# Tile 3's base two steps later, y of tile 0 first, the last tile in halves, and slots 4 to 9 in one run

## The edit

- The bases and parts of tile 1 and of tile 3 are prepared at later steps, as is tile 1's fold; the turning of tile 4 comes two steps later too.
- ScalarE writes y of tile 0 before it rounds the rows of tile 1; the relu for the sum of tile 0 comes after that rounding.
- Layer 1 of the last tile is done as twenty steps of 256 columns, each half with its own accumulator, eviction and sum.
- Slots 4 to 6 and 7 to 9 of a tile came in two runs of four DMAs each; they come in one run of four, which waits until slot 9's buffer is free. Rows on either side are 12 KB for a tile of 512 columns, instead of 6.

```
-RUNS = [(1, 4), (4, 7), (7, 10)]
+RUNS = [(1, 4), (4, 10)]
...
-LAST_ORDER = [(1, i) for i in range(S1)]
+LAST_ORDER = [(1, i) for i in range(2 * S1)]
...
-PREPARE = {1: ((0, -1), (0, -1), (0, 3)), 2: ((1, 2), (1, 4), (1, 5)), 3: ((2, 1), (2, 2), (2, 3)),
-           4: ((2, 10), None, None), 5: ((3, 9), None, None), 6: ((4, 6), None, None)}
+PREPARE = {1: ((0, -1), (0, 3), (0, 5)), 2: ((1, 2), (1, 4), (1, 5)), 3: ((2, 3), (2, 4), (2, 5)),
+           4: ((2, 12), None, None), 5: ((3, 9), None, None), 6: ((4, 6), None, None)}
...
-FOLD_AT = (0, 1)
+FOLD_AT = (0, 4)
...
+def halved(t, layer):
+    return layer == 1 and t == NT - 1
...
+def step_cols(t, layer):
+    return cols(t) // 2 if halved(t, layer) else cols(t)
...
             def products(n):
                 t, layer, i = order[n]
+                half, i = divmod(i, S1)
...
+                w = step_cols(t, layer)
                 if first_step and t and fresh:
-                    pe.wait_ge(y1_out if layer else y0_out, t - 1 if layer else 3 * t)
+                    pe.wait_ge(y1_out if layer else y0_out, t + half - 1 if layer else 3 * t)
...
-                    last = nc.tensor.matmul(acc(layer, t)[:, 0:cols(t)], weights, z[:, n % NZ, c, 0:cols(t)],
+                    last = nc.tensor.matmul(acc(layer, t + half)[:, 0:w], weights, z[:, n % NZ, c, 0:w],
...
-                pe.wait_ge(feat1_last, 1)
+                pe.wait_ge(feat1_last, 2)
...
             def layer1_out(t):
-                act.wait_ge(w_done, number[(t, 1, S1 - 1)] + 1)
                 if t >= 2:
                     act.wait_ge(feat_made, t - 1)
-                nc.scalar.activation(relus[:, t % 2, 0, 0:cols(t)], acc(1, t)[:, 0:cols(t)], ACT.Relu, bias=bias1[:, :])\
-                    .then_inc(y1_out, 1)
+                w = step_cols(t, 1)
+                for half in range(2 if halved(t, 1) else 1):
+                    act.wait_ge(w_done, number[(t, 1, S1 - 1 + S1 * half)] + 1)
+                    nc.scalar.activation(relus[:, t % 2, 0, half * w:(half + 1) * w], acc(1, t + half)[:, 0:w],
+                                         ACT.Relu, bias=bias1[:, :]).then_inc(y1_out, 1)
...
             prepare(0)
             base_out(0)
+            act.wait_ge(biases_in, 16 * BIASES)
+            ys_out(0)
             prepare(1)
-            act.wait_ge(biases_in, 16 * BIASES)
-            layer0_out(0)
+            relus0_out(0)
             base_out(1)
...
+                if halved(t, layer):
+                    mine = slice(i // S1 * HALF, (i // S1 + 1) * HALF)
+                    nc.vector.tensor_tensor(
+                        z[:, n % NZ, 0:w, 0:c // 2].rearrange("p k (d b) -> p k d b", d=D),
+                        operand.rearrange("p k (d b) -> p k d b", d=D)[:, :, :, mine],
+                        factor.rearrange("p (d b) -> p d b", d=D)[:, :, mine].unsqueeze(1)
+                        .to_broadcast([128, w, D, HALF]), ALU.mult).then_inc(z_made, 1)
+                    return
...
-            last_sum(1)
+            for half in range(2):
+                last_sum1(half)
```

More of the change, by code:

```diff
@@ L94, with step1 @@
 assert all(bent(p + k) == (bent(p) + k) % F for p, n in BENT_PIECES for k in range(n))
+def step1(i):
+    return STEPS1[i % S1]
 def chunks(layer, i):
+    i = i % S1 if layer else i
     return [c for c in (2 * i, 2 * i + 1) if c < (C1 if layer else C0)]
 def slots_of(layer, i):
-    j = STEPS1[i][0] if layer else i
+    j = step1(i)[0] if layer else i
     return [s for s in (2 * j, 2 * j + 1) if s < (SLOTS if layer else C0)]
@@ L649, in layer0_out, with ys_out @@
             def layer0_out(t):
+                ys_out(t)
+                relus0_out(t)
+            def ys_out(t):
                 act.wait_ge(w_done, number[(t, 0, S0 - 1)] + 1)
@@ L661, in layer0_out, with relus0_out @@
                         .then_inc(y0_swapped, 1)
+            def relus0_out(t):
+                w = cols(t)
                 if t >= 2:
@@ L764, in pair_products @@
                         dve.wait_ge(base_made, t + 1)
-                if layer and STEPS1[i] == (0, 1):
+                if layer and i < S1 and STEPS1[i] == (0, 1):
                     dve.wait_ge(y0_swapped, 4 * (t + 1))
@@ L781, in pair_products @@
                     dve.wait_ge(w_done, n - NZ + 1)
-                factor = y2[:, t % 2, STEPS1[i][1], 0:c] if layer else bent_of(t)
+                factor = y2[:, t % 2, step1(i)[1], 0:c] if layer else bent_of(t)
+                if halved(t, layer):
[6 more added lines that the diff above has]
+                    return
                 nc.vector.tensor_tensor(z[:, n % NZ, 0:w, 0:c], operand,
@@ L841, in sum_over_d, with last_sum0, last_sum1 @@
                                         mybir.AxisListType.X, ALU.add).then_inc(feat_made, 1)
[L843 to L851, removed]
+            def last_sum0():
+                dve.wait_ge(y0_out, 3 * NT)
+                nc.vector.tensor_reduce(feats[H1:128, 1, STARTS[NT - 1]:B],
+                                        relus[H1:128, (NT - 1) % 2, 1, 0:cols(NT - 1)].rearrange("p (d b) -> p b d", d=D),
+                                        mybir.AxisListType.X, ALU.add).then_inc(feat0_last, 1)
+            def last_sum1(half):
+                w, at = step_cols(NT - 1, 1), STARTS[NT - 1] + HALF * half
+                dve.wait_ge(y1_out, NT + half)
+                src = relus[:, (NT - 1) % 2, 0, half * w:(half + 1) * w]
+                nc.vector.tensor_reduce(feats[:, 0, at:at + HALF], src.rearrange("p (d b) -> p b d", d=D),
+                                        mybir.AxisListType.X, ALU.add).then_inc(feat1_last, 1)
             nc.vector.memset(top1b[:, :], 0.0).then_inc(blanked, 1)
@@ L891, in _ @@
                     if t == NT - 1 and p == 3:
-                        last_sum(0)
-            last_sum(1)
+                        last_sum0()
+            for half in range(2):
+                last_sum1(half)
             dve.wait_ge(mlp_in, 16 * MLPS)
```

## The program it belongs to

```
e = stack([tbl_f[ids[:, f]] for f in 39 fields], axis=1)         # (2048, 39, 16), b x f x d
y0 = relu(W0 (128 x 39*39) @ pairs(e, e) + b0)                   # for each b and d
y1 = relu(W1 (128 x 64*39) @ pairs(y0[:, :64], e) + b1)
z  = sum over d of concat([y0[:, 64:], y1], axis=1)              # (2048, 192)
h  = relu(concat([z, dense_ctx]) @ W_top1 + b_top1)              # 208 -> 512
h  = relu(h @ W_top2 + b_top2)                                   # 512 -> 256
return h @ W_top3                                                # 256 -> 1
```

## The kernel as it stood

| what | value |
|---|---|
| median of 3 runs | 231.88 us (231.05 to 237.1) |
| profiled execution, its own time | 231.86 us |
| span of its slowest core (core 4) | 230.1 us |
| span of core 7 / of core 3, the shortest | 229.4 / 226.5 us |
| TensorE busy, core 4 | 211.1 us (92%) |
| VectorE / ScalarE / GpSimd busy, core 4 | 158.7 / 57.3 / 121.6 us |
| DMA, core 4 | 26.12 MB, mean 114 GB/s |
| TensorE's wait just before tile 3's base, cores 0, 3, 4, 5, 7 | 3.18, 2.63, 3.64, 1.49 us, none |

### Profiler output for the unedited kernel

How to read it: one execution, slowest core, us unless ns; L and a number is a source line. 1 busy time by engine, 2 the same in 40 slices (tenths; PEclk the granted TensorE clock), 3 DMA queues, 4 the chain that set the end, 5 groups by cost and what they waited for, 6 DMA issues and landing times.

```text
span 230.1 us, 2000 instructions; the slowest of 8 cores (226.5 to 230.1 us)
## 1 busy us (share of the span) xinstructions
PE 211.1 (92%) x610; PEld 106.0 (46%) x613; DVE 158.7 (69%) x171; ACT 57.3 (25%) x101; POOL 121.6 (53%) x159
## 2 busy tenths in 40 slices
PE   0295999999399999999999999999999999999996
PEld 0143788654244444444444444444444663444454
DVE  4075769764836999945998899389939964199412
ACT  2024316117400360008104500350036210450011
POOL 2788888888888898888889898500000000000000
PEclk9999999999979999999999999999999999999999
DMA  6612463298059559859838992992893000000000
GB/s 133 174 22 48 134 144 77 46 229 177 5 125 244 113 133 235 170 119 223 177 63 201 227 252 71 216 238 49 201 219 71 3 0 0 0 0 0 3 0 0
DMA packets 12486, 26.12 MB, mean 114 GB/s; under 512 B 5151, under 2 KB 7512, under 8 KB 11836
## 3 DMA queue, kind: packets, MB, share of 16 engines
q1 hardware_dynamic: 8278, 23.80, 44.0%
q0 software_dynamic: 2560, 0.66, 3.6%
q10 hardware_dynamic: 1638, 1.53, 3.0%
HBM read 24.82 MB, written 1.16 MB: 113 GB/s over the span
## 4 chain that ended last, share of the span: by engine, by line
PE 72%; issue 0%; DVE 0%; ACT 0%; DVEq 0%
PE ps L477 67%; PE ps L515 1%; PE ps L499 1%; PE ps L548 1%; PE ps L464 1%; PE ps L508 0%; PE ps L541 0%; PE ps L521 0%; PE ps L494 0%; DVE weighted L900 0%; PE ps L527 0%; PE ps L455 0%; PE ps L554 0%; ACT score L708 0%; DVEq L167 0%
## 5 line engine op out<-in xcount | busy, mean ns | idle before, releaser
L477 PE MATMUL ps<-z,w1s 128*128 128x512 f32 (+1 forms) x360 | 143.0, 551 | 3.2 <-DVE z L783 3.1
L783 DVE TENSOR_TENSOR z<-rots,y 128x1024 f32<-128x1024 f32 (+1 forms) x80 | 88.0, 1150 | 29.3 <-ACT y L656 23.6
L477 PEld LDWEIGHTS ps<-z,w1s 128*128 128x128 f32 x360 | 68.3, 192 | 72.5 <-issue 66.1
L424 POOL DMA_INDIRECT wide_rows<-tables,idx x50 | 66.7, 1334 | 13.5 <-POOL strip L419 13.0
L477 PE MATMUL ps<-z,w0s 128*128 128x512 f32 (+1 forms) x126 | 51.0, 546 | 0.0
L656 ACT ACTIVATE y<-ps,bias 64x512 f32<-64x512 f32 (+1 forms) x18 | 11.4, 633 | 106.9 <-PE ps L477 90.6
L424 POOL DMA_INDIRECT rows<-tables,idx x30 | 30.3, 1010 | 12.0 <-POOL strip L419 5.7
L477 PEld LDWEIGHTS ps<-z,w0s 128*128 128x128 f32 x126 | 23.3, 190 | 22.9 <-issue 20.8
L419 POOL MEMSET strip<- 128x256 f32 x75 | 24.4, 325 | 0.1
L660 ACT ACTIVATE y<-ps,bias 32x512 f32<-32x512 f32 (+1 forms) x36 | 22.7, 630 | 0.9
L783 DVE TENSOR_TENSOR z<-rots 128x1024 f32<-128x1024 f32 (+1 forms) x20 | 20.7, 1086 | 0.7 <-DMA rots<-copies 0.5
(11 more groups left out here) (56 smaller groups left out, 53.9 us busy)
## 6 DMA issues: line engine op xcount, KB each, us to landing
rots<-copies SPq DMA_DIRECT2D x64, 192.0 KB
rots<-copies SPq DMA_DIRECT2D x20, 256.0 KB
rots<-copies SPq DMA_DIRECT2D x12, 96.0 KB
rots<-copies SPq DMA_DIRECT2D x15, 64.0 KB
w1s<-w_all SPq DMA_DIRECT2D x1, 896.0 KB
wide_rows<-tables,idx POOLq DMA_INDIRECT x50
copies<-turned ACTq DMA_DIRECT2D x15, 40.0 KB
top<-wt SPq DMA_DIRECT2D x1, 512.0 KB
```

Of the source, the lines that this page charges most:

```text
L424: pool.indirect_dma_start(row_of(t, j), None, tables, bass.IndirectOffsetOnAxis(ap=idx[:, at:at + 1], axis=0))\
L477: last = nc.tensor.matmul(acc(layer, t)[:, 0:cols(t)], weights, z[:, n % NZ, c, 0:cols(t)], start=first_step and c == 0, stop=final and c ...
L783: nc.vector.tensor_tensor(z[:, n % NZ, 0:w, 0:c], operand, factor.unsqueeze(1).to_broadcast([128, w, c]), ALU.mult).then_inc(z_made, 1)
```

## Forecast, written ahead of the run

The prediction took TensorE to bound the kernel. From 231.9 us it took 1.6 (slowest core, 230.1 to 228.5) and 0.6 for runs without such a late core, giving 229.7 us, between 227.3 and 231.5.

## Timing with the edit

The edit cost 2.0% of the run time.

| | before | changed |
|---|---|---|
| median | 231.47 us (4 runs) | 236.47 us (4 runs) |
| ratio | | 1.0199, 95% interval 1.0112 to 1.0286 |
| span of the slowest core in the profiled execution | 230.1 us (core 4) | 232.7 us (core 7) |
| spans of the other seven | 226.5 to 229.4 us | 226.9 to 230.2 us |
| TensorE busy, slowest core | 211.1 us | 211.8 us |

The changed kernel is about 2% slower. The ratio compares undisturbed runs only (234.55, 236.28 and 236.43 us of the changed kernel), without one of 269.93 us, on a die with a lowered clock, and others that stood well above. The profiled execution is the fastest one, 234.55 us; in it seven cores end within 2.3 us of where they were, and the slowest one is what moved, by 3.3 us (core 7, 229.4 to 232.7 us). In the other two, one or two cores stand out at 233.4 to 234.6 us.

What follows compares the result with a forecast made beforehand.

Steps and rivals of the forecast that it cites:

- The larger run frees no time that anything waited for: Slots 4 to 9 merged into one run: claimed to free no time that anything waited for, with no term booked.
- The sum: Whole kernel: 231.9 us less 1.6 (slowest core 230.1 to 228.5) and 0.6 for runs without such a late core: 229.7 us.
- The rival: Tile 4's operands: slots 4 to 6 land late, 2 us in each of three tiles, 236 us; slower by over 2%: 0.05.
- The later base: TensorE's 3.64 us wait for tile 3's base on core 4: two more steps of products ahead take off 3.4 us.
- y of tile 0 first: At the start, TensorE's 2.83 us wait for tile 0's layer 1: y written earlier wins 0.9 us there.
- The halves: Tail, last tile: next to nothing won; TensorE is held by its bias matmuls, only 0.16 us is a wait.
- The slowest core: Core 7 wins only 0.9 us, 229.4 to 228.5 us, and takes over from core 4, 230.1 to about 226.6.

## Looking back

### Why the prediction was wrong

The forecast was 229.7 us, within 2% of the kernel before, and the kernel took 236.47 us. **The main cause is the merging of slots 4 to 6 and 7 to 9 into one run under one semaphore.** Two kernels that differ in nothing else, both with short writes between VectorE's products, took 230.29 us with two runs and 237.17 us with one. Without these writes the same comparison shows little (235.6 against 236.47 us, ratios 1.0139 and 1.0199), because the kernel with two runs then loses as much to something else, told below. Layer 0 of a tile uses slots 0 to 6. Its third product needs slots 4 and 5, and with one semaphore it waits until slots 7 to 9 are in too, which it never reads.

- **"The larger run frees no time that anything waited for": the step that failed.** The sum gave the merged run no term. It frees nothing, but it costs. In the kernel before, the third product of tile 4's layer 0 waited for no DMA on any core. In the changed kernel VectorE waits for one there, 2.84 us on the slowest core, and TensorE stands 4.21 us. Not all of the 4.21 us is the merged run's: VectorE had already stood 4.74 us at the tile's first product, which needs only slots of the other run. With two runs, a core that stood 4.18 us at the first product and not at the third let TensorE wait 1.18 us. The difference, some 3 us, is the merged run's share.
- **The rival was the right one, and its condition was in the traces.** The prediction named this wait as the way to a slower kernel, at 236 us. It bet against it because VectorE runs ahead of TensorE. The lead does cover it where TensorE has not gained: with the merged run alone on the kernel before, seven of eight cores let TensorE wait not at all at that product, and the ratio was 1.0102. Moving tile 3's base brought TensorE some 3 us forward, while the load of tile 4 started 0.4 to 2.5 us later than before, core by core; so the two parts of the change meet. The rival was off in two points. Slots 4 to 6 of tile 4 did not start late for slot 9's buffer: the DMAs of the load were issued without a pause. And not three tiles pay 2 us each on TensorE but one, tile 4, up to 4.21 us and then with the clock. That its 236 us is what was measured is in part luck.
- **The later base: right for its place, and worth more there than was booked, but not kept.** 3.4 us were to come off on the core with the longest wait. That wait, 2.6 to 3.7 us on six of eight cores, is 0.52 us at most after. On core 4 the granted clock had been 0.57 and 0.58 in the two stretches of 2 us behind it, another 1.7 us that the sum did not have. But moved alone in the kernel before, the base won only in five of twelve runs (228.57 to 231.44 us); the other seven took 234.35 to 236.08 us, with gathers held beside VectorE's products and with waits of up to 3.30 us at 99 us for gathered rows. In the changed kernel the gain is lost again by 100 us. From the third product of tile 4's layer 0 to the end of the last tile TensorE of the kernel before had 135 chunks at 0.858 us and 5.0 us of the first MLP run, 120.8 us without a pause; counted back from 222.75 us it began them at 101.9 us on core 4. The changed kernel begins them at 102.34 us on core 7. Then they take 123.1 us, since the granted clock is 0.63 and 0.52 in the next two stretches of 2 us, which is 2 x (0.37 + 0.48) = 1.7 us of the 2.3; the halved steps of the last tile are 0.1 us of it, and the rest is not explained.
- **y of tile 0 first: mis-sized.** 0.9 us were to be won at the start. TensorE's wait there fell from between 2.78 and 2.91 us to 1.93 us on three cores and from 4.32 to 2.61 us on core 7, but it was 1.93 us already on four. Two waits come back for it, 0.3 to 0.6 us at 27 us for tile 1's fold on six cores and 0.4 to 1.3 us at about 40 us. With the slots in two runs again the second was 0.3 us at most on any core (0.8 us on one, once the short writes were added, which come later in the kernel), so most of it belongs to the merged run: VectorE stands there for tile 1's slots, 1.15 us on core 0, and not at all on that core with two runs.
- **The halves: right.** The tail was held by TensorE's own bias matmuls. 0.16 us of waiting went there and 0.1 us came in matmuls.
- **The slowest core.** The forecast took over one execution's late core 7. Which core is last changes from run to run, and what decides is how many cores let TensorE wait long at tile 4, and lose clock there too: in the changed kernel cores 4 and 7 (2.13 and 4.21 us), with the short writes added four cores (3.79 to 4.22 us). These are the cores on which VectorE had stood longest at the tile's first product (2.36 and 4.74 us; 4.32 to 4.65 us). What sets them apart is known only in part: of the four with the short writes, three had a granted clock of 0.50 in a stretch between 22 and 30 us.

A second loss lies under the first, and the prediction had nothing of it. With the slots in two runs and all else changed, the kernel still took 235.6 us. A gather of tile 7 was held for 9.91 us beside a row of nine VectorE products on three cores, and TensorE waited 4.8 to 5.4 us at 140 us. Writes of 0.11 us between the products removed the hold and brought that kernel to 230.29 us, ratio 0.9848. This is about what the sum had claimed for the whole change (229.7 of 231.9 us, 0.9905), but with writes that the change does not contain, so it does not make the sum right. The held gather is not the cause of the changed kernel's own time: in its profiled execution one gather was held, for 4.24 us, and with the same short writes it stayed at 1.0211.

Not tried: the start and the halves by themselves, and the short writes on the kernel before, so how much of the 230.29 us is theirs and how much the later base's is open.

### What to carry to other kernels

A semaphore stands for the last byte of everything under it. Before transfers are merged, look up the first reader of each part; here slots 4 to 6 have a reader a stage ahead of slots 7 to 9. A wait that a lead covers is no proof of slack: whatever moves the bottleneck engine forward uses that lead up, so count the arrivals behind a gain (loads, gathers, clock) before the gain is booked. With eight cores the slowest one sets the time, and a wait that is harmless on four of them is the result on the other four.

### What the runs showed of the hardware

**Back-to-back VectorE products with both operands in SBUF can hold a GpSimd gather to the end of the row.** Undisturbed gathers take GpSimd 0.95 us, beside products up to about 2 us. Held ones took 4.2, 6.51, 9.91 and 10.52 us. The kernel before has nine of them, eight of 4.2 us in rows of four products and one of 9.90 us on core 5 in a row of nine; none held TensorE up by more than 1.15 us. Core 4 of it, VectorE and GpSimd:

```profile
119.88 4.62 DVE L783 TENSOR_TENSOR z<-rots,y 128x1024 f32<-128x1024 f32 x4
121.09 4.24 POOL L424 DMA_INDIRECT wide_rows<-tables,idx  x1 [0.27 <-POOL strip L419]
```

The products end at 124.50, the gather at 125.33, 0.83 us later, as in a row of nine in the kernel with two runs and no short writes (127.57 and 128.40). Of the 27 held gathers in the eight profiles, 26 began 1.19 to 1.24 us after the row did, at the seam of its first two products, and one 0.60 us after. The moment is not enough by itself: on core 3 of the changed kernel a gather began 1.21 us into a row of nine and took 1.96 us. What decides was not found. With a write of 0.11 us that reads nothing after every second product, the kernel with two runs went from eight held gathers to none; in rows that took 0.14 us longer than usual the hold ended after 6.51 us, before the row did.
The Trainium skill, "SBUF — State Buffer", section "Who interferes with whom", says that a VectorE instruction with two SBUF inputs contends with a GpSimd instruction that reads SBUF. Section "SBUF: two separate sides" of the same page of the Trainium skill says that whichever of the two starts first has the port pair for the whole instruction. The operands agree with the traces, where every hold was beside products with both inputs in SBUF; but here the gather waited through up to eight instructions and not through one, and the measurement decides.

**A wait of 2 us can cost nearly as much again, and one of 3.7 us nothing more.** After TensorE had idled 2.13 us on core 4 of the changed kernel, six matmuls took 4.54 us; after 1.47 us on core 3 they took 2.84. The granted clock of the two stretches behind the wait on core 4 was 0.55 and 0.60, near the lower of its two levels (1.2 and 2.4 GHz). The length of the wait alone does not tell: before tile 3's base, in the kernel before, waits of 3.18 and 3.74 us on cores 0 and 2 left the clock at 1.00, while 3.64 us on core 4 and 2.83 us on core 6 brought it to 0.57 and 0.56.
